# Copies of the merge's off-diagonal blocks and of the transposed norm: on ScalarE in place of VectorE

## The edit

ScalarE makes the two copies of the transposed norm (`act_lt` for `dve_lt`) and, for each of the four `U1` banks, the two copies of its blocks of 32 into `TT` (`act_merge` with "U1"). VectorE keeps the transposition of one of these blocks into `Tn` (`v_t21`). In ScalarE's order the copies of the norm stand behind `act_rv`, ahead of `act_clear`; those of `U1` stand behind the second spread of the diagonal blocks, ahead of the exponentials 2 to 5.

```diff
@@ -600,12 +600,6 @@
                                     lncol[:, 24 + 2 * s:25 + 2 * s], lncol[:, 30 + s:31 + s],
                                     ALU.subtract, ALU.mult).then_inc(v_xn, 1)
 
-            def dve_lt(e, m):
-                for g in range(2):
-                    b, n = USE["lt", m, g]
-                    e.wait_ge(bank_full[b], n)
-                    e.tensor_copy(lnT[:, g * 1024:(g + 1) * 1024], psb(b)).then_inc(bank_read[b], 1)
-
             def dve_M(e, n):
                 sb_, sn = USE["cs", n]
                 e.wait_ge(bank_read[sb_], sn)
@@ -752,10 +746,6 @@
                 for hp in (2 * half, 2 * half + 1):
                     us = slice(8 * hp, 8 * hp + 8)
                     b, n = USE["U1", m, hp]
-                    p3 = un(PS[b][:], 64)
-                    e.wait_ge(bank_full[b], n)
-                    e.tensor_copy(TT3[0:32, us, 32:64], p3[0:32, :, 0:32])
-                    e.tensor_copy(TT3[64:96, us, 96:128], p3[64:96, :, 32:64]).then_inc(bank_read[b], 1)
                     e.wait_ge(bank_read[b], n)
                     e.transpose(Tn3[32:64, us, 0:32], TT3[0:32, us, 32:64]).then_inc(v_t21, 1)
 
@@ -837,7 +827,6 @@
                 e.memset(onescol[:], 1.0).then_inc(v_set, 1)
                 dve_stats(e, 0)
                 dve_norm(e, 0)
-                dve_lt(e, 0)
                 for it in range(-2, NMA):
                     m, n, d = it, it + 1, it + 2
                     vm, vn, vd, vl = valid(m), valid(n), valid(d), valid(it + 3)
@@ -879,8 +868,6 @@
                         dve_norm(e, it + 3)
                     if vn:
                         elim(e, n, 17, 19)
-                    if vl:
-                        dve_lt(e, it + 3)
                     for half in range(2):
                         if vm:
                             dve_bc(e, m, 2 * half)
@@ -910,6 +897,12 @@
                 if m:
                     e.wait_ge(v_xn, 2 * m)
                 e.activation(lncol[:, 30:32], lncol[:, 28:30], AF.Exp, scale=-0.5).then_inc(a_ln, 1)
+
+            def act_lt(e, m):
+                for g in range(2):
+                    b, n = USE["lt", m, g]
+                    e.wait_ge(bank_full[b], n)
+                    e.copy(lnT[:, g * 1024:(g + 1) * 1024], psb(b)).then_inc(bank_read[b], 1)
 
             def act_Kt(e, n, hp):
                 b, f = USE["Kt", n, hp]
@@ -1051,7 +1044,11 @@
             def act_merge(e, m, nm, hp):
                 b, n = USE[nm, m, hp]
                 e.wait_ge(bank_full[b], n)
-                if nm == "U2":
+                if nm == "U1":
+                    us, p3 = slice(8 * hp, 8 * hp + 8), un(PS[b][:], 64)
+                    e.copy(TT3[0:32, us, 32:64], p3[0:32, :, 0:32])
+                    e.copy(TT3[64:96, us, 96:128], p3[64:96, :, 32:64]).then_inc(bank_read[b], 1)
+                elif nm == "U2":
                     e.copy(TT3[0:64, 8 * hp:8 * hp + 8, 64:128],
                            un(PS[b][:], 64)[0:64, :, :]).then_inc(bank_read[b], 1)
                 else:
@@ -1126,6 +1123,7 @@
             def act_a(e):
                 e.wait_ge(v_set, 1)
                 act_ln(e, 0)
+                act_lt(e, 0)
                 for it in range(-2, NMA):
                     m, n, d = it, it + 1, it + 2
                     vm, vn, vd = valid(m), valid(n), valid(d)
@@ -1138,6 +1136,8 @@
                         for hp in range(4):
                             act_merge(e, m, "Z1", hp)
                         act_spread_T(e, m, "t")
+                        for hp in range(4):
+                            act_merge(e, m, "U1", hp)
                     if vn:
                         for idx in range(2, 6):
                             act_e(e, n, idx)
@@ -1186,6 +1186,8 @@
                         for hp in range(4):
                             act_f2(e, d, hp)
                         act_rv(e, d)
+                    if valid(it + 3):
+                        act_lt(e, it + 3)
                     if vm:
                         if valid(m + 1):
                             act_clear(e, m)
```

## What the kernel has to compute

```python
q, k, v = silu(x @ Wq), silu(x @ Wk), silu(x @ Wv)      # x: layer norm of the input
log_f = log_sigmoid(x @ Wf1 @ Wf2)
beta = sigmoid(x @ Wbeta) * 2.0
k = l2norm(k);  k_ = -beta[..., None] * k
gk = interleave(log_f, zero);  a = interleave(k_ * exp(log_f), k_)
bb = interleave(k, k); kk = interleave(zero, k); vv = interleave(zero, v); qq = interleave(zero, q)

def step(S, inp):
    g, a_t, b_t, k_t, v_t, q_t = inp
    bS = einsum('bhk,bhkv->bhv', b_t, S)
    S = exp(g)[..., None] * S + a_t[..., None] * bS[:, :, None, :] + k_t[..., None] * v_t[:, :, None, :]
    o = einsum('bhk,bhkv->bhv', q_t, S)
    return (S, o)
...
y = out * sigmoid(x @ Wog1 @ Wog2)                      # then an RMS norm per head
x = x + y @ Wo
h = relu(layernorm(x) @ w1 + b1);  x = x + h @ w2 + b2
```

## The kernel as it stood

| | |
|---|---|
| timed runs, median (lowest to highest) | 2871.16 us (2694.72 to 2905.38), 3 runs |
| profiled execution, its own time | 2691.72 us |
| its span, slowest core (all cores) | 2689.8 us (2673.3 to 2689.8) |
| busy: TensorE, weight load | 2029.8 us (75%), 1406.9 us (52%) |
| busy: VectorE | 1433.2 us (53%) |
| busy: ScalarE | 1154.7 us (43%) |
| busy: GpSimd | 574.2 us (21%) |
| chain that ended last, by engine | PE 55%, DVE 20%, issue 10%, DMA 4%, ACT 4% |

### Its profile

How to read it: one execution, slowest core, us unless ns; L and a number is a source line. 1 busy time by engine, 2 the same in 40 slices (tenths; PEclk the granted TensorE clock), 3 DMA queues, 4 the chain that set the end, 5 groups by cost and what they waited for, 6 DMA issues and landing times.

```text
span 2689.8 us, 53011 instructions; the slowest of 8 cores (2673.3 to 2689.8 us)
## 1 busy us (share of the span) xinstructions
PE 2029.8 (75%) x17733; PEld 1406.9 (52%) x17733; DVE 1433.2 (53%) x2645; ACT 1154.7 (43%) x2179; POOL 574.2 (21%) x403
## 2 busy tenths in 40 slices
PE   3537735687366776677678665569999999999999
PEld 2325614455154564455356433346677766677665
DVE  1578855888468788878888888311111111111110
ACT  1336624566255565565556554422233322233222
POOL 2203302123031232233123222231112111122100
PEclk8668867888677887888788776779999999999999
DMA  9443394333942323333242210551121111121100
GB/s 199 150 118 119 117 136 118 134 123 123 133 146 99 136 101 126 134 119 116 97 145 97 106 56 21 189 176 48 48 81 61 48 48 48 63 79 48 48 16 32
DMA packets 60003, 269.12 MB, mean 100 GB/s; under 512 B 9665, under 2 KB 9953, under 8 KB 51426
## 3 DMA queue, kind: packets, MB, share of 16 engines
q1 hardware_dynamic: 52674, 241.60, 26.2%
q0 software_dynamic: 7072, 24.13, 7.3%
HBM read 239.52 MB, written 58.72 MB: 111 GB/s over the span
## 4 chain that ended last, share of the span: by engine, by line
PE 55%; DVE 20%; issue 10%; DMA 4%; another core or an unknown queue 4%; ACT 4%; DVEq 1%; SPq 0%; POOL 0%; ACTq 0%; POOLq 0%
PE PB L1616 16%; PE PB L1602 16%; PE PB L279 7%; PE PB L318 4%; DVE tmp L683 3%; DVE Tl L685 3%; DVE lam L717 2%; PE PB L438 1%; PE PB L243 1%; PE PB L422 1%; PE PB L404 1%; DVE TT L758 1%; DMA W_bf<-Wv 1%; PE PB L389 1%
## 5 line engine op out<-in xcount | busy, mean ns | idle before, releaser
L1500 ACT ACTIVATE hfm<-PB,b1c 128x256 bf16<-128x256 f32 x512 | 242.8, 475 | 635.9 <-PE PB L1602 635.5
L1602 PE MATMUL PB<-lnTB,W_bf 128*128 128x256 bf16 x4096 | 459.6, 274 | 15.7 <-ACT hfm L1500 14.7
L1616 PE MATMUL PB<-W_bf,hfm 128*128 128x512 bf16 x2048 | 444.6, 379 | 0.0
L1602 PEld LDWEIGHTS PB<-lnTB,W_bf 128*128 128x128 bf16 x4096 | 401.6, 98 | 67.6 <-issue 16.2
L1208 POOL TENSOR_TENSOR W_bf<-W_bf,E 128x1024 bf16<-128x1024 bf16 x64 | 135.7, 2121 | 993.8 <-ACT E L1007 993.8
L1616 PEld LDWEIGHTS PB<-W_bf,hfm 128*128 128x128 bf16 x2048 | 200.4, 98 | 238.2
L1547 DVE TENSOR_TENSOR xB<-PB,xB 128x512 f32<-128x512 f32 x64 | 44.3, 692 | 503.9 <-PE PB L1616 503.9
L279 PE MATMUL PB<-W_bf 128*128 128x256 bf16 x1024 | 166.8, 334 | 93.7 <-ACT W L1124 90.0
L1555 POOL TENSOR_TENSOR xB<-xB,xR 128x1024 f32<-128x1024 f32 x32 | 75.0, 2365 | 675.8 <-DMA xR<-x 675.8
L685 DVE TENSOR_TENSOR Tl<-Tl,tmp 128x31 f32<-128x31 f32 (+15 forms) x496 | 176.7, 356 | 52.7 <-DVE tmp L683 1.4
L683 DVE TENSOR_TENSOR tmp<-Tl,cTf 128x31 f32<-128x31 f32 (+15 forms) x496 | 172.3, 347 | 42.0 <-DVE cTf L669 0.2
(11 more groups left out here) (163 smaller groups left out, 3503.8 us busy)
## 6 DMA issues: line engine op xcount, KB each, us to landing
W_bf<-wbf_Wq SPq DMA_DIRECT2D x15, 2048.0 KB, 8.5
W_bf<-wbf_Wv SPq DMA_DIRECT2D x15, 2048.0 KB, 8.5
WB<-wbf_Wo SPq DMA_DIRECT2D x14, 2048.0 KB, 10.4
WB<-wbf_Wk SPq DMA_DIRECT2D x13, 2048.0 KB, 9.1
W_bf<-x SPq DMA_DIRECT2D x16, 1024.0 KB, 6.4
x2scratch<-W SPq DMA_DIRECT2D x64, 256.0 KB, 2.4
wbf_w<-w POOLq DMA_DIRECT2D x2, 8192.0 KB, 86.8
xB<-x2scratch SPq DMA_DIRECT2D x16, 1024.0 KB, 5.0
```

The source lines that it names most:

```text
L1500: e.activation(hfm[:, hs * MACRO:(hs + 1) * MACRO], PS[UPB[i % 3]][:, 0:MACRO], AF.Relu, bias=b1c[:, hs:hs + 1]).then_inc(s_h, 1)
L1602: t = e.matmul(PS[UPB[i % 3]][:, 0:MACRO], W1q[hs // 8][:, kk * D + hs % 8 * 128:kk * D + (hs % 8 + 1) * 128], lnTB[m % 2][:, kk * MACRO:( ...
L1616: t = e.matmul(PS[DNB[i]][:], hfm[:, hs * MACRO + s * 128:hs * MACRO + (s + 1) * 128], W2[:, hs * D + j * 512:hs * D + (j + 1) * 512], sta ...
```

## Timing with the edit

Slower: a run takes 1.5% more time than it did.

The changed kernel is slower: 1.0154 times the kernel before, 95% interval 1.012 to 1.0187, about 41 us of 2693 (32 to 50 by the interval).

What follows compares the result with a forecast made beforehand. VectorE was taken to bound the loop around the change; of about 4.7 us a pass leaving it, a net 0.3 to 1.3 us over 16 passes, 5 to 20 us off 2691.7, gave 2680 us, range 2640 to 2890.

Steps and rivals of the forecast that it cites:

- VectorE bounds the kernel around the change: Attention loop, pass of some 93 us: elimination, merge and q and k products follow almost without a gap on VectorE.
- The norm's term: Transposed norm's copies on ScalarE: second broadcast product starts near 925.2, not 924.0; about 1.2 us a pass lost.
- The ScalarE copy: Block copies on ScalarE: half the columns of a 0.51 us copy make about 0.3 us, eight 2.4 us.
- the merge: Block copies ahead of the exponentials: VectorE's second product some 0.5 us later, the fourth and M 1.5 to 2.5 us earlier.
- The sum: Norm and merge together: net gain 0.3 to 1.3 us a pass, over 16 passes 5 to 20 us.
- The way to slower that the prediction named: ScalarE block copy of 0.42 us: exponentials 3.4 us late, merge gains nothing, norm's 1.2 us stay; near 2715 us.

## Review

### Why the prediction was wrong

The forecast was about 12 us faster, 2680 us, inside a range of 2640 to 2890; the kernel became 1.54% (about 41 us) slower. The range held the time only because it was made to cover all three timed runs of before (2694.72 to 2905.38 us); that was no merit of the reasoning, and the direction was wrong.

**The main cause.** The block copies left VectorE, but while VectorE made them GpSimd's product had run undisturbed. In the kernel before, VectorE copied blocks out of PSUM, 0.41 us each, while GpSimd formed its product of k and the exponentials in 1.93 us; the two did not disturb each other. With the copies on ScalarE, ahead of the exponentials that both products need, VectorE reaches its own product, which it makes in two halves, at the same time as GpSimd reaches its, and these do not run side by side: VectorE's second half takes 2.42 us in place of 0.68 and ends 0.55 us after GpSimd. The third pair collides in the same way; the fourth had done so before. With the blocks alone on ScalarE the kernel took 1.011 times the kernel before, about 30 us more. With GpSimd's product cut to an eighth in both kernels that loss was gone (2654.82 us with the blocks on ScalarE, 2661.33 with them on VectorE). The other part is the norm's: with its copies alone on ScalarE the kernel took 1.0047, about 13 us more, because TensorE's broadcast of the output norm waits for the PSUM bank that the copy frees, and VectorE for the broadcast. TensorE's granted clock was lower too, 0.79 against 0.81 over these passes; but of the 44 us by which the 13 turns from the third pass to the last grew (mean of the 8 cores) the longer stretches of merge and norm make 42, so the clock can have cost little.

The Trainium skill, "SBUF — State Buffer", section "Who interferes with whom", states that a VectorE instruction with two SBUF inputs contends with a GpSimd instruction that reads SBUF, that the pair of ports they share is an exclusive lock, and that whichever comes second is fully blocked until the other's instruction ends. This case's trace agrees: VectorE's 0.68 us product ended 0.55 us after GpSimd's, and GpSimd's product, when it came during VectorE's first half, took 2.45 us in place of 1.93. The section also says that a VectorE instruction with at most one SBUF input does not contend with GpSimd, outside the modes that use both of VectorE's ports; this agrees as well: here block copies out of PSUM took 0.41 us and transpositions 0.43 us beside a GpSimd product, as they do alone.

Point by point:

- **That VectorE bounds the kernel around the change was right,** and so a stretch of it that grows or shrinks shows in the time roughly in full. Over 13 turns, from the third pass to the last, a stretch 1.70 us longer (blocks on ScalarE) made 25 us, one 1.42 us longer (norm on ScalarE) 14 us, and one 1.19 us shorter (norm on ScalarE, broadcast ahead of its transposes) 16 us less, in the mean of the 8 cores.
- **The norm's term was right.** It was forecast that ScalarE would reach the norm's copies only behind its logarithms, that the second broadcast product would wait for the bank, and that 1.2 us a pass would be lost. The stretch grew by 1.42 us; by itself this half cost 1.0047, about 13 us. When TensorE made the broadcast ahead of the norm's transposes, so that it no longer stood behind ScalarE's copies, VectorE's wait for it fell from 31.1 to 1.5 us and the kernel took 0.9912 times the kernel before.
- **The ScalarE copy was mis-sized a little.** Eight block copies were put at 2.4 us by halving the columns of a 0.51 us copy. They took 3.0 us, 0.38 us each: with half the columns a copy lost only a quarter of its time. That made the exponentials 3.0 us late, not 2.4.
- **The step that failed** is the merge: the second product was to start 0.5 us later, then the fourth 1.5 to 2.5 us earlier, because the copies between the products are gone. The second started 1.23 us later (6.18 us after the first pair, where it had been 4.95) and the fourth 1.8 us later (14.97 against 13.16). The sum gave VectorE the time of the copies and put a meeting of its products with GpSimd's at nothing, without a reason; in that pass it cost 1.74 us in each of two second halves (2.42 in place of 0.68). The fourth one of the kernel before, 2.42 us long beside GpSimd's product, already showed this price.
- **The way to slower that the prediction named,** a ScalarE copy of 0.42 us that makes the exponentials 3.4 us late, was put at 2715 us (its terms, 16 times 1.2 us, make 2711) and was only half of it. The exponentials came 3.0 us late; with GpSimd's product cut they were as late, and the kernel lost nothing. So their lateness can eat what the missing copies save (the fourth product then started 12.2 us after the first, 12.0 with the blocks on VectorE), but the loss comes from VectorE and GpSimd starting together. With the third and fourth exponentials ahead of the block copies, and the blocks still on ScalarE, the collision at the second product went away and the kernel took 0.997 of the kernel before.

What stays open: the two remedies (exponentials ahead of the block copies, broadcast ahead of the norm's transposes) were not run together, and the new order of the broadcast was not run with the norm on VectorE.

### What to carry to other kernels

Before work is taken off a busy engine, look at what another engine does in the same microseconds: a copy out of PSUM can be the time in which a neighbour's product runs undisturbed, and without it two products with SBUF inputs meet. When one line's instructions of one shape have two lengths in a trace (0.68 and 2.42 us here), find what runs beside the long ones, and price the changed order with the length that it will have there. A copy that frees a PSUM bank is best left to the engine that comes to it first; if it must move, change the order in which the banks are taken as well (0.9912 in place of 1.0047 here).

### What was not expected of the hardware

A VectorE product of 128 x 512 with both inputs in SBUF takes 0.68 us alone and up to 2.42 us when a GpSimd product started just ahead of it: it waits for nearly the whole of the other. Copies out of PSUM (0.41 us) and transpositions of 32 x 256 (0.43 us) beside the same GpSimd product kept their length. The copy of a 32 x 256 block out of PSUM takes 0.36 us on ScalarE and 0.41 to 0.42 us on VectorE, so that neither engine is much the cheaper one for it.
